# An adaLN transformer block on eight cores: the affine step of both layer norms written back into its PSUM bank, and the low halves of the rows taken from there by VectorE instead of GpSimd

### Which function is being tuned?

```python
mod = (silu(c) @ Wmod).reshape(B, 6, 1, 512)        # sa, ca, ga, sb, cb, gb
ga, gb = signed gates with |g| >= 0.25
h = layernorm(x) * (1 + ca) + sa
x = x + ga * attention(h, Wq, bq, Wk, bk, Wv, bv, Wo, bo)   # windows of 128 rows, stride 64, averaged
h = layernorm(x) * (1 + cb) + sb
x = x + gb * (h @ (W + lora).T + b)
```

### What does the change do?

The tiles `h1` and `h2` go. ScalarE writes the affine step back into the PSUM bank that it reads, and takes the high half from that bank. VectorE takes the low half from the bank (bank minus high half); GpSimd has no part in it any more. TensorE's next transposes into a bank wait for the low half instead of for the affine step. ScalarE's affine step no longer waits for GpSimd. The half tiles repeated at the ends of the ring are no longer split again: ScalarE copies both halves of them from the ring, after the values of the step; the first repeat, at tile 0, is left out (the place is zeroed). In VectorE's order the split of tile s-2 stands between the sum of the attention output and the maximum of the scores, and the split of tile s+7 right after the negated maximum, ahead of the second norm's statistics; in the prologue seven splits, and an eighth in step 0, stand between its weight splits and modulation products.

```diff
-        first_h = (h1, h2) * GROUP
...
         def copies(t):
-            if t % RING == 0:
+            if t == RING:
                 return [(slice(0, HALF), slice(HALF + RING * P, HALF + RING * P + HALF))]
...
                 def transpose_n1(t):
...
-                        pe.wait_ge(h1_made, t - 1 if t < GROUP else t)
+                        pe.wait_ge(h1_lo, t - 1 if t <= GROUP else t)
...
                         if t > 0:
-                            pe.wait_ge(h2_made, t)
+                            pe.wait_ge(h2_lo, t + 1 if t == N - 1 else t)
...
-                def modulate(dst, src, scale, bias, made, part=slice(0, CH)):
+                def modulate(bank, scale, bias, made, part=slice(0, CH)):
                     for k in range(part.start, part.stop):
-                        last = act.activation(dst[:, k, :], src[:, chunk(k)], ACT.Identity,
+                        last = act.activation(bank[:, chunk(k)], bank[:, chunk(k)], ACT.Identity,
                                               bias=modc[:, bias, k:k + 1], scale=modc[:, scale, k:k + 1])
...
-                    high(hT[:, HI, :, slot(t)], dst[:], h1_hi)
+                    high(hT[:, HI, :, slot(t)], as_cols(t1_bank(t)[:]), h1_hi)

                 def copy1(t):
                     for cols, place in copies(t):
-                        high(hT[:, HI, :, place], (first_h[t] if t < RING else h1)[:, :, cols], copy_hi)
+                        at = slot(t).start
+                        act.wait_ge(h1_lo, t + 1)
+                        for w in (HI, LO):
+                            act.activation(hT[:, w, :, place], hT[:, w, :, at + cols.start:at + cols.stop].bitcast(F32),
+                                           ACT.Copy)
...
-                            high(h2T[:, t % 2, HI, part, :], h2[:, part, :], h2_hi)
+                            high(h2T[:, t % 2, HI, part, :], as_cols(bank_t2[:])[:, part, :], h2_hi)
...
+                def low_h1(t):
+                    dve.wait_ge(h1_hi, t + 1)
+                    low(hT[:, LO, :, slot(t)], as_cols(t1_bank(t)[:]), hT[:, HI, :, slot(t)], h1_lo)
+
+                def low_h2(t):
+                    dve.wait_ge(h2_hi, t + len(h2_parts(t)))
+                    for part in h2_parts(t):
+                        low(h2T[:, t % 2, LO, part, :], as_cols(bank_t2[:])[:, part, :], h2T[:, t % 2, HI, part, :], h2_lo)
...
+                    t = s + FF1
+                    if has(t, N - 1):
+                        low_h2(t)
                     t = s
                     if has(t):
...
+                    t = s + T1
+                    if has(t) and s > 0:
+                        low_h1(t)
                     t = s - 1
                     if has(t):
                         variance2(t)
...
-                def split_h1(t):
-                    src = first_h[t] if t < RING else h1
-                    pool.wait_ge(h1_hi, t + 1)
-                    low(hT[:, LO, :, slot(t)], src[:], hT[:, HI, :, slot(t)]).then_inc(h1_lo, 1)
-                    for cols, place in copies(t):
-                        pool.wait_ge(copy_hi, copied(t))
-                        low(hT[:, LO, :, place], src[:, :, cols], hT[:, HI, :, place]).then_inc(copy_lo, 1)
...
-                    t = s + FF1
-                    if has(t, N - 1):
-                        for n, part in enumerate(h2_parts(t)):
-                            pool.wait_ge(h2_hi, t + n + 1)
-                            low(h2T[:, t % 2, LO, part, :], h2[:, part, :],
-                                h2T[:, t % 2, HI, part, :]).then_inc(h2_lo, 1)
-                    t = s + T1
-                    if has(t):
-                        split_h1(t)
```

More of the change, by code:

```diff
@@ L83, in adaln_block_program @@
         n2 = sb("n2", [P, D])
-        h1 = sb("h1", [P, CH, P])
-        h2 = sb("h2", [P, CH, P])
         soft = sb("soft", [P, 3, 2 * P])
@@ L176, in adaln_block_program @@
             sem(f"{n}_made") for n in ("u", "t1", "s", "v", "pt", "y", "t2", "o")]
-        u_hi, pt_hi, h1_made, h1_hi, copy_hi, h2_made, h2_hi, exp_made, v_hi = [
-            sem(n) for n in ("u_hi", "pt_hi", "h1_made", "h1_hi", "copy_hi", "h2_made", "h2_hi", "exp_made", "v_hi")]
+        u_hi, pt_hi, h1_made, h1_hi, h2_made, h2_hi, exp_made, v_hi = [
+            sem(n) for n in ("u_hi", "pt_hi", "h1_made", "h1_hi", "h2_made", "h2_hi", "exp_made", "v_hi")]
         dve_init, u_lo, pt_lo, v_lo, st1_made, mv1_made, ve1_made, n1_made, kap0_made, kap_made, kap_scaled = [
@@ L188, in adaln_block_program @@
                              "proba_made", "prob_made")]
-        pool_init, h1_lo, copy_lo, h2_lo, rstd1_made, rstd2_made, r1_added, r2_added = [
-            sem(n) for n in ("pool_init", "h1_lo", "copy_lo", "h2_lo", "rstd1_made", "rstd2_made", "r1_added",
+        pool_init, h1_lo, h2_lo, rstd1_made, rstd2_made, r1_added, r2_added = [
+            sem(n) for n in ("pool_init", "h1_lo", "h2_lo", "rstd1_made", "rstd2_made", "r1_added",
                              "r2_added")]
@@ L218, in copies @@
             return []
-        def copied(t):
-            return sum(bool(copies(n)) for n in range(t + 1))
         chunk = lambda n: slice(n * P, (n + 1) * P)
@@ L228, in adaln_block_program, with t1_bank @@
         y_banks, last_o = (bank_y, bank_u), (bank_x, bank_v)
+        def t1_bank(t):
+            return first_t1[t] if t < GROUP else bank_t1
         def h2_parts(t):
@@ L312, in transpose_n1 @@
                 def transpose_n1(t):
-                    src, dst = (first_n[t], first_t1[t]) if t < GROUP else (n1, bank_t1)
+                    src, dst = first_n[t] if t < GROUP else n1, t1_bank(t)
                     pe.wait_ge(n1_made, t + 1)
@@ L481, in _ @@
                             pe.wait_ge(row_taken, 1)
-                        elif t == 1:
-                            pe.wait_ge(h1_made, GROUP)
-                        else:
+                        elif t > 1:
                             pe.wait_ge(u_lo, t - 1)
@@ L579, in modulate1 @@
                 def modulate1(t):
-                    dst, src = first_h[t] if t < RING else h1, first_t1[t] if t < GROUP else bank_t1
                     act.wait_ge(t1_made, t + 1)
@@ L584, in modulate1 @@
                         act.wait_ge(mod_made, summed[SA])
[L585 to L590, removed]
+                    modulate(t1_bank(t), CA, SA, h1_made)
                     act.wait_ge(h1_made, t + 1)
@@ L593, in modulate1 @@
                         act.wait_ge(s_made, t - T1 + 1)
-                    high(hT[:, HI, :, slot(t)], dst[:], h1_hi)
+                    high(hT[:, HI, :, slot(t)], as_cols(t1_bank(t)[:]), h1_hi)
                 def copy1(t):
                     for cols, place in copies(t):
-                        if t == T1:
-                            act.wait_ge(s_made, 1)
-                        high(hT[:, HI, :, place], (first_h[t] if t < RING else h1)[:, :, cols], copy_hi)
+                        at = slot(t).start
[3 more added lines that the diff above has]
+                                           ACT.Copy)
                 def split_vo(j):
@@ L645, in _ @@
                 modulate1(0)
-                copy1(0)
                 split_vo(2)
@@ L698, in _ @@
                             act.wait_ge(mod_made, summed[SB])
-                        else:
-                            act.wait_ge(h2_lo, t)
                         if t == N - 1:
@@ L711, in _ @@
                         for n, part in enumerate(h2_parts(t)):
-                            modulate(h2, bank_t2, CB, SB, h2_made, part)
+                            modulate(bank_t2, CB, SB, h2_made, part)
                             act.wait_ge(h2_made, t + n + 1)
-                            high(h2T[:, t % 2, HI, part, :], h2[:, part, :], h2_hi)
+                            high(h2T[:, t % 2, HI, part, :], as_cols(bank_t2[:])[:, part, :], h2_hi)
                     if s == -1:
@@ L733, in _ @@
                         high(z_row[:], bank_t2[:], z_row_taken)
-                    if has(t) and s > 0:
-                        copy1(t)
                     t = s
@@ L750, in _ @@
                     if s == 0:
-                        copy1(T1)
                         act.wait_ge(bvo_made, 1)
@@ L756, in _ @@
                         high_values(t)
+                    t = s + T1
+                    if has(t):
+                        copy1(t)
                     if s == 1:
@@ L896, in _ @@
                 dve.reduce_sum(kap_parts[:, 1:2], z_ca[:], AX_X).then_inc(z_step, 1)
+                low_h1(0)
                 modulation(GA, stage[:, 0])
                 low_vo(2)
+                low_h1(1)
                 gates(GA, 0)
@@ L904, in _ @@
                 low_vo(3)
+                low_h1(2)
                 dve.wait_ge(kap_summed, 1)
@@ L909, in _ @@
                 variance1(GROUP + 1)
+                low_h1(3)
                 modulation(GB, stage[:, 0])
@@ L970, in _ @@
                         gate_vo(3)
+                        low_h1(s + T1)
```

(13 more changed lines are left out.)

### Where does the old version spend its time?

The page is one execution under the profiler, slowest core; times in us unless marked ns, Lnnn a source line. Parts: engine busy times, 40 slices in busy tenths (PEclk is TensorE's granted clock), DMA queues, the critical chain, the costliest instruction groups (busy, mean ns, idle before and its releaser), DMA issues.

```text
span 291.8 us, 3915 instructions; the slowest of 8 cores (289.6 to 291.8 us)
## 1 busy us (share of the span) xinstructions
PE 249.3 (85%) x1244; PEld 203.0 (70%) x1244; DVE 242.7 (83%) x544; ACT 144.4 (49%) x388; POOL 126.2 (43%) x126
## 2 busy tenths in 40 slices
PE   7992979991898389989797979799999997988885
PEld 6781756670776268868686868688888885776674
DVE  2587799999899878989898989888887887887774
ACT  3642855891345337637373636484345445436332
POOL 1021244696085818271625344363532523632551
PEclk9997799997599969999999999999999999999999
DMA  6999949900610010100010001001001000100012
GB/s 148 265 316 297 288 134 259 274 16 13 202 36 3 1 36 0 38 1 36 0 39 0 36 0 38 10 27 39 0 36 38 0 36 0 38 37 0 36 39 72
DMA packets 10680, 21.07 MB, mean 72 GB/s; under 512 B 1294, under 2 KB 1550, under 8 KB 10660
## 3 DMA queue, kind: packets, MB, share of 16 engines
q1 hardware_dynamic: 10372, 20.82, 23.5%
q10 hardware_dynamic: 288, 0.01, 0.1%
HBM read 16.63 MB, written 4.19 MB: 71 GB/s over the span
## 4 chain that ended last, share of the span: by engine, by line
DVE 42%; PE 35%; ACT 9%; DMA 5%; SPq 4%; issue 4%; POOL 0%; DVEq 0%; ACTq 0%
DVE stage L810 7%; ACT soft L746 5%; DMA x_sb<-wv_wo 5%; DVE weights L1036 4%; DVE max_k L1018 3%; DVE win_max L1016 3%; DVE neg_max L1022 3%; DVE uT L925 2%; DVE junk L985 2%; PE bank_t L516 2%; PE bank_o L308 2%; DVE soft L1040 2%; DVE soft L1042 2%; PE bank_s L308 2%; PE bank_s L493 2%
## 5 line engine op out<-in xcount | busy, mean ns | idle before, releaser
L575 ACT ACTIVATE h<-bank_t,modc 128x128 f32<-128x128 f32 x116 | 43.5, 457 | 14.4 <-PE bank_t L320 11.7
L746 ACT ACTIVATE soft<-bank_s,neg_max 64x128 f32<-64x128 f32 x64 | 22.6, 356 | 42.3 <-DVE neg_max L1022 42.1
L1076 POOL TENSOR_TENSOR h2T<-h,h2T 128x512 fp32r<-128x512 f32 (+1 forms) x16 | 19.6, 1228 | 45.7 <-ACT h2T L567 45.7
L1076 POOL TENSOR_TENSOR hT<-h,hT 128x512 fp32r<-128x512 f32 (+1 forms) x20 | 25.3, 1273 | 24.8 <-ACT hT L567 24.8
L810 DVE CUSTOM_DVE_ANT_0 stage<-stage,r_row 128x512 f32<-128x512 f32 x24 | 27.0, 1178 | 0.9 <-DMA stage<-wmodT 0.9
L308 PE MATMUL bank_v<-vo_w,hT 128*128 128x512 f32 x68 | 26.7, 392 | 0.0
L309 PE MATMUL bank_v<-vo_w,hT 128*128 128x512 f32 x68 | 26.7, 392 | 0.0
L310 PE MATMUL bank_v<-vo_w,hT 128*128 128x512 f32 x68 | 26.5, 389 | 0.0
L308 PE MATMUL bank_s<-hT,uT 128*128 128x256 f32 x64 | 19.4, 303 | 7.1 <-DVE uT L925 7.1
L1080 POOL TENSOR_TENSOR rstd<-ve,minus_half 128x1 f32<-128x1 f32 x12 | 7.7, 646 | 40.0 <-DVE ve L771 40.0
L567 ACT ACTIVATE pT<-bank_s 128x256 fp32r<-128x256 f32 x16 | 6.1, 384 | 38.0 <-PE bank_s L493 38.0
(11 more groups left out here) (262 smaller groups left out, 763.9 us busy)
## 6 DMA issues: line engine op xcount, KB each, us to landing
stage<-wmodT SPq DMA_DIRECT2D x6, 1024.0 KB, 9.4
x_sb<-x SPq DMA_DIRECT2D x16, 256.0 KB, 6.2
out<-x_sb SPq DMA_DIRECT2D x15, 256.0 KB, 2.0
x_sb<-wv_wo SPq DMA_DIRECT2D x4, 512.0 KB, 13.9
x_sb<-wq_wk SPq DMA_DIRECT2D x3, 512.0 KB, 8.4
stage<-wT SPq DMA_DIRECT2D x1, 1024.0 KB, 10.2
x_sb<-wq_wk SPq DMA_DIRECT2D x2, 256.0 KB, 3.5
r_row<-bo SPq DMA_DIRECT2D x1, 256.0 KB, 8.1
```

The costliest lines, as they stand in the source:

```text
L575: last = act.activation(dst[:, k, :], src[:, chunk(k)], ACT.Identity, bias=modc[:, bias, k:k + 1], scale=modc[:, scale, k:k + 1])
L746: last = act.activation(dst[rows, keys], scores[rows, keys], ACT.Exp, bias=neg_max[rows, half + w:half + w + 1], scale=SCALE, accum_out=su ...
L1076: return pool.tensor_tensor(dst, src, high.bitcast(F32), ALU.subtract)
```

### What were the times without the change?

| | before |
|---|---|
| profiled execution, its own time | 293.61 us |
| span of the profiled (slowest) core; of all cores | 291.8 us; 289.6 to 291.8 us |
| granted TensorE clock, mean over the cores | 0.95 to 0.97 |
| TensorE busy | 249.3 us, 85% |
| VectorE busy | 242.7 us, 83% |
| ScalarE busy | 144.4 us, 49% |
| GpSimd busy | 126.2 us, 43% |
| chain that ended last, by engine | VectorE 42%, TensorE 35%, ScalarE 9%, DMA 5% |
| GpSimd splits into `h2T`: count, busy, mean | 16, 19.6 us, 1228 ns |
| GpSimd splits into `hT`: count, busy, mean | 20, 25.3 us, 1273 ns |
| ScalarE affine step into `h1`/`h2`: count, busy, mean | 116, 43.5 us, 457 ns |

### What did the forecast say?

VectorE was taken to bound steps 3 to 7, TensorE from step 9. Terms -7.5 (steps 3 to 7), -2 (steps 1 and 2), -0.5 (prologue), -1 (last steps) gave -11: 283.2, put at 284.0 us, 8 in 10 between 279 and 290.

### Did it help?

Change in run time: -5.5%.

The kernel after takes 277.51 us (median of 5 runs), the kernel before 293.99 us; the ratio is 0.9445, 95% interval 0.9407 to 0.9484.

A forecast was written before the change was run, and what follows sets the result against it.

The forecast's parts named there:

- That VectorE bounds steps 3 to 7 and is stretched by the splits, and TensorE bounds what comes after: Steps 3 to 7: waits run mostly through VectorE, made late partly by GpSimd; from step 9 TensorE is full.
- the floor that the forecast had read from step 8: Step 8, with four transposes: a step takes 12.1 us; from step 9 on, 11.7 us with TensorE full.
- 7.5 us for five steps: Steps 3 to 7: VectorE's chain shortens by 1.7 us, TensorE gives back its idle 1.5 at most; five steps, -7.5 us.
- That the prologue gives next to nothing: Prologue: eight VectorE splits cost 4.8 us against about five removed stalls of 1.1 us; entered as -0.5 us.
- The term for the stretches: Prologue: about five removed stalls of 1.1 us, as where a product beside a split takes 1.77 us instead of 0.68.
- the forecast's own 0.6 each: Each split moved to VectorE costs 0.6 us from start to start; eight in the prologue cost 4.8 us.
- That the last steps give 1 us more and the middle ones nothing: Steps 9 to 12 are TensorE's: 0; the last steps lose one stretched maximum each: -1 us.
- new collisions: Whole kernel: two engines then nearly tie and new collisions are likely, so 284 instead of the summed 283.2 us.
- That the sum could turn to 306 us, the stalls moving onto the sums: Rival: stalls move onto GpSimd's sums, VectorE pays 31 more splits, about 306 us; slower by over 1% had chance 0.05.

### Why was the prediction wrong?

**The main cause.** The gain of 16.5 us is that VectorE no longer stands still beside GpSimd's splits. With idle GpSimd operations of the same length put back in the places of the old splits, read by nobody and waited for by nobody, steps 3 to 7 take 69.7 us again instead of 60.5, as before the change, and the two cores that can be compared span 293.7 and 294.9 us, more than the 290.5 and 290.4 before. (VectorE has its own splits on top in that kernel, so a small part of the gain that is no collision could hide behind them.) It is not that they hold back GpSimd's own results: up to step 12 VectorE waited for GpSimd not at all, and TensorE as long (1.5 us) with them as without. Shorter idle operations (1.03 us instead of 1.29) took the time from 277.5 to 289.4 us: 284.0 us with those of the prologue alone, 283.4 us with those of the steps alone.

**That VectorE bounds steps 3 to 7 and is stretched by the splits, and TensorE bounds what comes after: right, with the size too small.** The step fell from 13.8 to 12.1 us, and 12.1 was the floor that the forecast had read from step 8. TensorE is busy without a gap from 105 to 145 us now. The forecast had 7.5 us for five steps by TensorE's idle 1.48 us, and 9.2 came. In four of the five steps it is 1.7 us each: the idle time of 1.5 is gone, and TensorE's busy time fell from 12.36 to 12.19 us a step. The first of the five fell by more, from 14.4 to 12.2 us.

**That the prologue gives next to nothing: the step that failed.** The forecast set 4.8 us for eight more splits on VectorE against about five removed stretches of 1.1 us, and entered 0.5 us net (its own terms give 0.7). Measured, the softmax of step 0 ends 8.0 us earlier (76.4 instead of 84.4 us). The term for the stretches was far too small: by the time that VectorE's instructions took beyond the shortest of their kind, 10.9 us went (17.3 before, 6.4 after), not 5.5. The group of the 24 modulation products alone fell from 27.0 to 15.1 us of busy time, and one of them had taken 6.70 us where 0.68 is its length. It stands in the page of the kernel before as a mean of 1178 ns, and as a row of 6.70 us in the timeline and in the chain of waits; I had seen only the ones of 1.77. Here the old split of tile 6 was the second link of a run of five GpSimd operations, 64.00 to 70.20 us, and VectorE got its turn after the last one. When in the kernel before that run was cut behind the second operation, the product took 3.03 us, and the softmax of step 0 came 1.7 us earlier by the stretch from u of tile 1, of which 0.7 us were left by step 7. So this one product is a part of the miss and not the whole: with the idle operations of the old length no product took longer than 1.8 us, and step 0 still came as late as before the change or later. The shorter idle operations in the prologue alone cost 6.5 us. Ahead of u of tile 1 five of the eight splits were added, about 3 us by the forecast's own 0.6 each, and VectorE still got there 2.1 us earlier: its stretches shrank by 3.6 us there, and its waits for TensorE by 1.3.

**That the last steps give 1 us more and the middle ones nothing: wrong, and hidden by the first miss.** Steps 8 and 9 became 1.3 us longer (0.8 counted on TensorE), the stretch behind step 12 2.3 us. With VectorE's chain shorter, GpSimd's two remaining sums run back to back and fall on other operations: the normalised tile of the second norm in step 7 took 1.51 us instead of 0.54, with TensorE waiting for what came behind, and in step 13 the first operation of the softmax tile took 1.33 us instead of 0.35. The forecast expected "new collisions" and set 0.8 us for them. That these come from the new rhythm is shown by the run with idle operations in the steps only: with a slower rhythm back, steps 8 and 9 took 23.5 us again and the stretch behind step 12 took 46.1 us (46.2 before the change, 48.5 after). Of the 2.3 us behind step 12 only 1.1 are this; on the three cores that kept their clock the stretch took 47.3 us. The rest is the lower clock that five of the eight cores were granted in step 13, after TensorE had sat idle 1.8 us. The rhythm alone does not bring that: with idle operations in the prologue only, or with the splits read from SBUF, TensorE sat idle as long there, and two cores had the lower clock in the first and none in the second.

**That the sum could turn to 306 us, the stalls moving onto the sums:** some did move, but for no more than the 2 to 2.4 us just named (0.8 to 1.3 and 1.1).

**The write-back** stood in the forecast only as a place to read from. With the affine step in SBUF and VectorE's splits from there the kernel took 282.9 us: a third of the gain, 5.4 us, comes only with the write-back, and VectorE's stretches were 5.8 us longer without it, up to step 7. That kernel also makes ScalarE wait for the low halves again; VectorE's waits for ScalarE did not grow by it. The split with two SBUF inputs made GpSimd's sum wait (1.77 us instead of 1.29), and that lengthened the maximum behind it from 0.32 to 0.80 us. The Trainium skill, "SBUF — State Buffer", section "Who interferes with whom", states that a VectorE instruction with two SBUF inputs contends with a GpSimd instruction that reads SBUF and one with at most one SBUF input, outside the 2-port modes, does not. By that rule, the traces agree on both sides: the split from SBUF collided, and the split from the bank takes 0.68 us at 127.58 us of the kernel after, with a GpSimd sum of 1.29 us beside it from 127.65 on. The Trainium skill, "SBUF — State Buffer", section "Summary: rules for kernel authors", has the second one of such a pair wait until the first finishes, and the sum that began 0.06 us behind the split and took 1.77 us agrees.

The Trainium skill, "GPSIMD Engine Reference", section "Specifications", gives GpSimd no access to PSUM; no run here shows it. So the write-back with GpSimd's splits was not tried, and its share was taken from the other side only.

**What stays open:** why the product waited for all five operations of one run, while in the kernel after a like operation got its turn inside a run of four (1.74 us beside 5.62). The five followed at 1.24 us each, the four at 1.40. Open too is why the lower clock in step 13 came on five cores here and on two or none in kernels with the same rhythm.

### What carries over to other kernels?

Before pricing a change that takes work off GpSimd, list every VectorE instruction that is longer than the shortest of its group, over the whole kernel and not only in the repeating part, and sum the excess beside GpSimd operations: here it was 17.3 us up to the softmax of step 0, 6 of them in a single product. Do not count such an excess as gain one for one: when that product was shortened by 3.7 us, step 0 came 1.7 us earlier. A cheap experiment separates the cost of such an operation from the value of its result: leave an idle one in its place that nobody waits for, as long as the old one, and look whether anybody waits longer for that engine's other results. When the work goes to VectorE, let it read one operand from PSUM (here 0.68 us beside a GpSimd sum), and look where the remaining GpSimd operations fall once the chain is shorter, as they move onto other instructions.

### What did the runs show of the hardware?

- One VectorE product stood still for five GpSimd operations in a row (6.70 to 6.74 us on eight cores, length 0.68), and for two when the run was cut (3.03 us). The Trainium skill, "SBUF — State Buffer", section "Summary: rules for kernel authors", has the second one wait until the first finishes; here the wait lasted for the whole gapless run, and the measurement decides.
- A GpSimd subtraction of 128x512 took 1.03 us when both inputs were one tile of 128 columns repeated, and 1.27 to 1.30 us from two tiles of 512.
- ScalarE's affine step takes 432 ns from PSUM to PSUM and 457 ns from PSUM to SBUF (116 of them in each kernel).
